# A first batch re-ordered: x2's second half, two E copies, v, u and W2's last block placed later, W2's blocks taken in another order

**Profile.** One profiled execution on the slowest core, in us unless ns is written; L12 is line 12 of the kernel. 1 busy time (PEld: TensorE's weight loads), 2 busy tenths in 40 slices (PEclk: granted clock), 3 DMA queues, 4 the chain that ended last, 5 costly groups with the idle time before them and its releaser, 6 DMA issues.

```text
span 477.9 us, 8194 instructions
## 1 busy us (share of the span) xinstructions
PE 463.7 (97%) x3184; PEld 424.8 (89%) x3184; DVE 411.1 (86%) x481; ACT 358.1 (75%) x383; POOL 82.6 (17%) x74
## 2 busy tenths in 40 slices
PE   3999989999999999999999999999999999999997
PEld 3979779898999989898999989898999989898995
DVE  5999899999999899997999799997999799997220
ACT  6969958777978879786968779786978879784011
POOL 1074001500106001420006001320017001320000
PEclk9999999999999999999999999999999999999999
DMA  8997317632457223921357123931347133831002
GB/s 282 407 414 260 123 34 281 176 103 82 137 163 217 82 67 113 342 62 60 132 174 211 55 94 99 334 84 60 132 145 241 44 104 99 307 69 46 0 1 88
DMA packets 25895, 70.75 MB, mean 148 GB/s; under 512 B 3472, under 2 KB 13968, under 8 KB 21776
## 3 DMA queue, kind: packets, MB, share of 16 engines
q1 hardware_dynamic: 17808, 66.81, 37.5%
q0 software_dynamic: 8064, 3.67, 6.4%
HBM read 60.51 MB, written 9.96 MB: 147 GB/s over the span
## 4 chain that ended last, share of the span: by engine, by line
PE 86%; ACT 5%; SPq 3%; DMA 2%; DVE 2%; issue 1%; POOL 1%; DVEq 0%; POOLq 0%
PE x_bank L610 45%; PE acc L635 35%; PE x_bank L623 3%; DMA w1b<-w 2%; PE acc L647 2%; PE acc L645 2%; ACT mask L346 1%; ACT tq L331 1%; ACT w2h L402 1%; DVE y L462 1%; SPq L198 1%; SPq L197 1%; POOL w1b L295 0%; SPq L207 0%; ACT outb L406 0%
## 5 line engine op out<-in xcount | busy, mean ns | idle before, releaser
L610 PEld LDWEIGHTS x_bank<-x,w1b 128*128 128x128 f32 x2048 | 232.1, 192 | 3.6 <-issue 2.0
L610 PE MATMUL x_bank<-x,w1b 128*128 128x128 f32 x2048 | 232.5, 275 | 0.7 <-DVE x L475 0.6
L331 ACT ACTIVATE tq<-xin,magic,rdelta 128x1024 f32<-128x1024 f32 x128 | 157.0, 1234 | 5.3 <-DVE y L450 3.6
L346 ACT ACTIVATE mask<-absx,negtop 128x1024 bf16<-128x1024 f32 x112 | 128.3, 1145 | 36.2 <-DVE y L462 35.6
L462 DVE COPY_PREDICATED y<-mask,uq 128x1024 f32<-128x1024 int16 x112 | 150.8, 1346 | 2.5 <-DVE y L462 0.5
L307 POOL DMA_DIRECT2D w1b<-ident x56 | 66.2, 1456 | 304.8 <-DMA w1b<-w 304.5
L441 DVE TENSOR_SCALAR tq<-tq,par 128x1024 f32<-128x1024 f32 x128 | 97.6, 763 | 0.7 <-ACT tq L331 0.4
L450 DVE TENSOR_SCALAR uq<-tq,ylow,yhigh 128x1024 f32<-128x1024 f32 x112 | 91.7, 819 | 0.2 <-DVE y L462 0.2
L635 PE MATMUL acc<-w2h,x2h 128*128 128x512 f32 x256 | 80.9, 393 | 1.1 <-DVE x2l L481 1.1
L635 PE MATMUL acc<-w2l,x2h 128*128 128x512 f32 x256 | 79.3, 391 | 1.4 <-DVE y L462 1.4
L635 PE MATMUL acc<-w2h,x2l 128*128 128x512 f32 x256 | 79.9, 389 | 0.0
(11 more groups left out here) (58 smaller groups left out, 224.9 us busy)
## 6 DMA issues: line engine op xcount, KB each, us to landing
w1b<-w SPq DMA_DIRECT2D x32, 1024.0 KB, 6.7
xin<-x SPq DMA_DIRECT2D x16, 512.0 KB, 4.3
out<-outb SPq DMA_DIRECT2D x14, 512.0 KB, 2.7
w2g<-w2n SPq DMA_DIRECT2D x4, 1024.0 KB, 10.7
w1b<-ident POOLq DMA_DIRECT2D x56, 64.0 KB, 4.4
ring<-w2t SPq DMA_DIRECT2D x6, 512.0 KB, 9.5
ua<-e_dram SPq DMA_DIRECT2D x16, 128.0 KB, 2.5
ua<-w2t SPq DMA_DIRECT2D x2, 512.0 KB, 8.8
```

Source lines behind the costliest of these rows:

```text
L331: nc.scalar.activation(tq[:, n % TQ, :], flat(xin, c % UN), ACT.Identity, bias=magic[:, 0:1], scale=rdelta[:, g:g + 1]).then_inc(t_ready, 1)
L346: nc.scalar.activation(mask[:, n % MK, :], absx[:, :], ACT.Relu, bias=negtop[:, g:g + 1], scale=1.0).then_inc(mask_ready, 1)
L610: last = nc.tensor.matmul(x2_bank[2 * t + i][:, o % HALF * P:(o % HALF + 1) * P], w1b[:, o, at:at + P], x1[:, t, k, :], start=(o % HALF == ...
```

**Timings so far.**

- median of 3 runs: 479.95 us
- time of the profiled execution: 479.68 us
- its span: 477.9 us
- TensorE matmuls busy: 463.7 us (97%)
- VectorE busy: 411.1 us (86%)
- ScalarE busy: 358.1 us (75%)
- GpSimd busy: 82.6 us (17%)
- chain that ended last, by engine: PE 86%, ACT 5%, SPq 3%, DMA 2%, DVE 2%

**Reference program.**

```python
# x: (8, 256, 1024) f32; G = 8 thresholds, deltas, zero points
def level(x):                                   # _L0
    gi = jnp.sum(jnp.abs(x)[..., None] <= thresholds, axis=-1)
    idx = jnp.minimum(gi, G - 1)
    d, zp = deltas[idx], zero_points[idx]
    q = (jnp.clip(jnp.round(x / d) + zp, 0, 63) - zp) * d
    return jnp.where(gi == G, 0, q)
x = x + level(x)                                                # x1
x = x + einsum('bsi,boi->bso', x, weight[itok_B_3_7])           # x2, by W1 of the batch
base = einsum('bsi,oi->bso', x, W)                              # W2, the same for all
low = einsum('bsi,bir->bsr', x, lora_A[itok_B_0_2])             # rank 32
x = x + base + einsum('bsr,or->bso', low, lora_B_w) * 0.5       # x3
Bx = einsum('bni,bri->bnr', x, B[itok_B_3_7])                   # rank 16
x = x + einsum('bnr,bor->bno', Bx, A[itok_B_3_7])               # out
```

**Patch.** All of it acts in the first batch. On ScalarE the copies of E banks 0 and 1 move from steps 12 and 13 to 18 and 19, W2's last block from step 16 to 17, v's rounding from 14 to 19 and u's from 21 and 22 to 23 and 24. On VectorE the first batch's second half of x2l moves from step 15 to 16, and v's split from 18 to 20. TensorE takes the first four W2 blocks in all three passes, then the last four with x2h and then with x2l, where it took both w2h passes of all eight blocks and then w2l of the first four; its wait on y is gone, and it waits for two of the four E copies before the second W1 product and for the other two before the second unit's W2 product. The other batches keep their order.

```diff
@@ -308,13 +308,13 @@
 
 
         DVE_D, ACT_G = 5, 10
-        ACT_E = (12, 13, 13, 14)
-        ACT_W2, DVE_W2 = (9, 10, 11, 12, 13, 14, 15, 16), (10, 11, 12, 13, 18, 19, 20, 21)
-
-        ACT_X2, DVE_X2 = (14, 16), (13, 15)
-
-        ACT_V, DVE_V, DVE_V0 = 14, 15, 18
-        ACT_U, DVE_U, DVE_U0 = 21, 23, 26
+        ACT_E = (18, 19, 13, 14)
+        ACT_W2, DVE_W2 = (9, 10, 11, 12, 13, 14, 15, 17), (10, 11, 12, 13, 18, 19, 20, 21)
+
+        ACT_X2, DVE_X2, DVE_X20 = (14, 16), (13, 15), (13, 16)
+
+        ACT_V, DVE_V, ACT_V0, DVE_V0 = 14, 15, 19, 20
+        ACT_U, DVE_U, ACT_U0, DVE_U0 = 21, 23, 23, 26
         ACT_LOW, DVE_LOW = 26, 27
         ACT_OUT = (30, 30, 31, 32)
         END = STEPS + PER + 1
@@ -419,10 +419,11 @@
                         round_x2(c, i)
                 for b in range(B):
                     s = n - PER * b
-                    if s == ACT_V:
+                    if s == (ACT_V if b else ACT_V0):
                         round_v(b)
-                    if s in (ACT_U, ACT_U + 1):
-                        round_u(b, s - ACT_U)
+                    for part in range(2):
+                        if s == (ACT_U if b else ACT_U0) + part:
+                            round_u(b, part)
                     if s == ACT_LOW:
                         round_low(b)
                     for q in range(ACCS):
@@ -555,7 +556,7 @@
                 if not ends_unit and 1 <= n < STEPS + 1:
                     clamp(n - 1)
                 for i in range(2):
-                    c, off = divmod(n - DVE_X2[i], G)
+                    c, off = divmod(n - (DVE_X20 if n < DVE_X2[1] + G else DVE_X2)[i], G)
                     if off == 0 and 0 <= c < UN * B:
                         split_x2(c, i)
                 if not ends_unit and 2 <= n < STEPS + 2:
@@ -658,22 +659,30 @@
                     for q in range(ACCS):
                         u_low(b - 1, q)
                     w1_x1(b, 0, range(U_AT, OT))
-                for k in range(KT):
-                    if k % HALF == 0:
-                        pe.wait_ge(x2l_ready, BANKS * b + k // HALF + 1)
-                    if first:
-                        if k == 0:
-                            pe.wait_ge(g_ready, 2)
+                if first:
+                    pe.wait_ge(g_ready, 2)
+                    pe.wait_ge(x2l_ready, 1)
+                    for k in range(HALF):
                         pe.wait_ge(w2h_ready, k + 1)
-                    elif k == 0:
-                        pe.wait_ge(out_ready, ACCS * (b - 1) + 2)
-                    product(0, k, HIGH if first else ALL)
-                if first:
-                    pe.wait_ge(y_ready, selections(2 * G - 1))
+                        product(0, k, HIGH)
                     for k in range(HALF):
                         pe.wait_ge(w2l_ready, k + 1)
                         product(0, k, LOW)
-                    pe.wait_ge(e_ready, 2 * EH)
+                    pe.wait_ge(x2h_ready, 2)
+                    for k in range(HALF, KT):
+                        pe.wait_ge(w2h_ready, k + 1)
+                        product(0, k, HIGH[0:1])
+                    pe.wait_ge(x2l_ready, 2)
+                    for k in range(HALF, KT):
+                        product(0, k, HIGH[1:2])
+                    pe.wait_ge(e_ready, EH)
+                else:
+                    for k in range(KT):
+                        if k % HALF == 0:
+                            pe.wait_ge(x2l_ready, BANKS * b + k // HALF + 1)
+                        if k == 0:
+                            pe.wait_ge(out_ready, ACCS * (b - 1) + 2)
+                        product(0, k)
                 pe.wait_ge(x1_ready, UN * b + 2)
                 w1_x1(b, 1, range(OT))
                 if first:
@@ -683,7 +692,9 @@
                 pe.wait_ge(vl_ready, 2 * (b + 1))
                 pe.wait_ge(x2l_ready, BANKS * b + 3)
                 v_x2(range(HALF))
-                if not first:
+                if first:
+                    pe.wait_ge(e_ready, 2 * EH)
+                else:
                     pe.wait_ge(out_ready, ACCS * b)
                 early = HALF // 2 if last else HALF
                 for k in range(early):
```

**Effect.** About level: a run takes 0.13% less time than it did.

The changed kernel takes 479.31 us (median; 478.55 to 479.94 us over 22 executions) against 479.88 us (479.67 to 480.31 us, 22 executions). The ratio is 0.9987, interval [0.9981, 0.9993]: a gain of about 0.6 us, real, but half of the forecast or less.

The account below looks back on a forecast made before the run. TensorE was taken to bound the kernel, 463.7 of 477.9 us busy. VectorE's 1.58 us wait goes and u's rounding gives back 0.3 to 0.45 us; net gain 1.2 to 1.6 us, so 478.5 us, range 478.1 to 479.5 us.

Parts of the forecast that it names:

- The likeliest case: Whole kernel: faster by over 0.2%, chance 0.72; within 0.2% had 0.2, slower 0.08.
- the path that I thought unlikely: After TensorE's single longer gap before the second W1 product: slow running as at its start, costing 2.2 us, about 480.6 us.
- The whole wait of 1.58 us goes: VectorE, first batch: ScalarE's second x2h starts near 53.35 us, asked for near 56.4 us; x1 comes near 62.45 us.
- TensorE finds all W2 blocks ready: TensorE, first batch: W2 work ends near 60.5 us, then 2 us idle in one piece; W1 near 62.6, not 64.17 us.
- The later E store, v and W1 loads have over 8 us of slack: DMA, first batch: the E store and the v and W1 loads come later but have over 8 us to spare.
- u's rounding ahead of the x2h costs 0.3 to 0.45 us: ScalarE: u's rounding delays the x2h VectorE waited 0.35 us for at 84.67 us, by 0.3 to 0.45 us.
- Nothing after 92 us takes the gain back: After 92 us: VectorE and ScalarE wait for each other or TensorE, so the net gain of 1.2 to 1.6 us stays.

Follow-up runs that it names:

- the new steps alone: Kernel before the change with only ScalarE's and VectorE's new steps; TensorE keeps its old order, with waits for the E copies as changed: 479.69 us, ratio 0.9989.

**Why the prediction was right in its range and wrong in its size.**

I predicted 478.5 us, range 478.1 to 479.5 us; it is 479.31 us. The direction and the range held. The likeliest case, a gain above 0.2%, did not come: the measured gain is 0.13%. That the median lies in the range is in part luck, as the kernel mostly took the path that I thought unlikely, and with my own price for that path it would have come out above 480 us.

**The main cause of the measured outcome.** The wait of 1.58 us that the change took from VectorE did bring x1 of the first batch's second unit, and with it TensorE's product of that x1 with W1 (the second W1 product), forward by 1.7 us. Most of it was lost because TensorE's idle time ahead of that product now lies in one long piece, 2.39 us in the profiled execution. There the granted clock falls to 0.50 (1.2 GHz) for some three microseconds, and the product takes 16.10 us instead of 14.53 us: 1.57 us of 1.70 us gone. The mean clock tells of such a fall in 13 of 22 executions (median 479.44 us); in the 9 in which it is 1.000 the median is 478.82 us. So a fall costs the whole kernel about 0.6 us and not 1.57 us: in four profiles of variants of the changed kernel in which the clock stayed, TensorE waited 0.53 to 1.42 us for the second batch's x1 instead. With the idle time cut up by one more wait, and the next load of x issued early so that ScalarE did not wait for it, the mean clock stayed at 0.999 or above in all 8 executions, the profiled one among them with 2.52 us of idle time in pieces of 0.62, 1.41 and 0.49 us, and the kernel took 478.54 us (ratio 0.9975); with the load early but the gap in one piece, on the same chip, the mean clock was lower in 7 of 11 and it took 479.25 us (ratio 0.9986); each of those seven was slower than all eight of the other. The other half of the proof is TensorE's new order without the earlier x1: a gap of 3.70 us, a lower clock in four executions of four, 481.5 us.

The Trainium skill, in "TensorE: Matmul & The Clock Gate", part 1 ("The HAM clock gate"), says that an idle TensorE is put back to half its clock, and that the number of slow matmuls at a kernel's start varies from run to run. The traces agree in both: the granted clock is 0.50 behind the gap of 2.39 us, and the kernel's first two groups of 16 matmuls of 128 columns took 3.62 and 2.52 us in the profile before and 3.20 and 1.95 us in the one after.

**Step by step.**

- *The whole wait of 1.58 us goes, as ScalarE's second x2h comes about 1.45 us earlier and is asked for a step later.* Right in what it gives: VectorE has no wait there any more, and x1 starts at 61.09 instead of 62.80 us. The x2h came only 1.04 us earlier (53.76 instead of 54.80 us), but VectorE asked for it at 56.24 us, so it was early enough.
- *TensorE finds all W2 blocks ready, idles 2 us in one piece and starts the second W1 product near 62.6 us.* Nearly: it waited 0.31 us for W2's last block, then 2.39 us, and started at 62.47 us. But I took this gap as free in the likeliest case. I named the slow restart as the strongest way to the other side, priced it at 2.2 us from the matmuls at the kernel's start, and gave a slower kernel a chance of 0.08. This is the step that failed. On the product it measured 1.57 us, and it comes in more than half of the executions. It did not turn the change into a loss, since 1.57 us is less than the 1.70 us won.
- *The later E store, v and W1 loads have over 8 us of slack.* Wrong for what stands among them. The load of x for the second batch's second unit stands behind the E stores, u, ids and v in SyncE's program, and slipped from 73.76 to 75.44 us while its reader moved forward. In the profile of the changed kernel it landed 5.2 us after its issue, just in time. With the idle time cut up and the load where the change leaves it, it landed 5.9 us after its issue in the profile, ScalarE waited 0.74 us for x, TensorE 1.40 us for the second batch's x1, and the kernel took 479.17 us; so there that load was the next limit. What it costs the changed kernel itself is not shown to be more than 0.1 us: with the load early alone, the executions with the clock kept had a median of 478.73 us, against 478.82 us with it late, on another chip.
- *u's rounding ahead of the x2h costs 0.3 to 0.45 us.* Somewhat more, and not tested alone. VectorE's wait for the x2h grew from 0.35 to 0.97 us; with the load of x out of the way it was 0.84 us, 0.49 us more than before, and u's 0.95 us lay in ScalarE's unbroken run up to it. Moving u one step later while the load was still late changed nothing (wait 1.72 and 1.76 us, medians 479.17 and 479.02 us with overlapping intervals).
- *Nothing after 92 us takes the gain back.* Right: from the start of the second batch to the end it is 384.4 us before and after.

With the idle time cut up and the load early the kernel reached 478.54 us, a gain of 1.2 us by the ratio, the low end of the 1.2 to 1.6 us that I had forecast as net. The path from VectorE's wait to the second W1 product was right; the clock behind the longer gap was put at nothing in the likeliest case, and the load of x was overlooked.

What stays open: why the executions of one kernel differ in the clock. The length of the gap may be part of it, which is not shown. TensorE's first matmuls reach full speed at different moments, and its first W2 matmuls began at 50.13 us in the profile with a gap of 2.39 us and a fall, and at 51.87 us in one with a gap of 1.50 us and none. But with the gap cut up and the load of x left late the mean clock was still 0.996 in two of 11 executions, the kernel before the change had 0.996 or lower in 3 of 27 beside it, and there is one profile of each kernel only. Nor is it shown where between a gap of 1.55 us, behind which the clock stayed, and one of 2.39 us, behind which it fell, the risk begins.

**What to carry to other kernels.**

Moving a wait off an engine can merge the idle pieces of the engine it feeds; look at the granted clock behind the merged gap, for one gap of 2.39 us slowed the work behind it by 1.57 us, where three pieces of 0.56 to 1.40 us, 3.03 us in all, slowed nothing. A wait put on purpose into otherwise idle time, so that some work is kept back to cut the gap in two, can keep the clock at next to no cost: with it the second W1 product started at 62.34 to 62.65 us, and without it at 62.47 us. When an engine's copy is moved later, walk the DMA-issuing engine's program from the wait on that copy to the end of the batch: every load behind it moves too, even those that have nothing to do with it.

**What the runs showed of the hardware that was not expected.**

- The clock fell after a gap of 2.39 us and after gaps of 3.70 and 3.71 us, whatever stood behind the gap (W1 or W2 matmuls). It did not always fall in the gap: by windows of 0.2 us it fell 0.1 us before the work resumed in the first, and about 0.5 and 0.8 us after that in the other two. In the profile of the changed kernel it rose again after some three microseconds of steady work. Gaps of 1.55 us and below were followed by full speed in the profiles taken.
- The cost follows the gap in some executions only: a mean clock of 0.996 or less in 13 of 22 with the change, 7 of 10 with the new steps alone and 7 of 11 with the early load and the gap in one piece, but in 3 of 30 of the three kernels with the gap cut up.
- The first matmuls of the kernel are slow without the granted clock showing it. Windows of the kernel after give 1.00 there while 16 matmuls of 128 columns take 3.20 us from 11.94 us on, against 1.95 us from 15.20 us on:

```profile
12.00:14.00 2.00, 2.00 (x11) 2.00 (x11) 2.00 (x3) 2.00 (x3) 0.00 (x0) 1.00 0.81 316
...
16.00:18.00 2.00, 2.00 (x21) 2.00 (x20) 2.00 (x5) 2.00 (x3) 0.00 (x0) 1.00 1.02 420
```

- The loads of SyncE wait in program order: "DMA: Bandwidth & Descriptors" of the Trainium skill, in the part on where the fixed 2 us of a DMA goes, says that a semaphore wait happens on the issuing sequencer, before the DMA goes out. The trace agrees: the load of x moved with the E stores that it does not depend on, from 73.76 to 75.44 us, and placed ahead of them in the program it went out at 62.22 us.
